# Eight-core adapter, attention and expert kernel: score products on 32-row quarters in pairs, a bias in three bf16 parts, new instruction orders, and casting transfers for the last two experts

## The chip, the cores and the metric

The kernel runs on all eight cores of one Trainium2 chip. Each core takes two of the sixteen samples, and no core waits for another. The metric is the device time of the slowest core in microseconds; lower is better. TensorE is called PE in the rows, VectorE DVE, ScalarE ACT, GpSimd POOL and SyncE SP.

## What is computed

A sample is a matrix x of 128 positions by 128 features. Cut to its stages, the reference is:

```
rotate pairs of features of x by theta, phi (sine, cosine)
h = gelu(x_rot @ down + b) ; y = x_rot + h @ (expert chosen by index, combined with up) ; layernorm
x2 = layernorm(y) * (1 + scale(t)) + shift(t)            # sinusoidal embedding of a step t
q, k, v = x2 @ Wq, Wk, Wv                                # 16 heads of 8 features
p = softmax(q k / sqrt(8) + bias[sample, head] + mask)   # 16 x 128 x 128 scores a sample
h2 = layernorm(x2 + (p v) @ Wo)
h3 = layernorm(h2 + W2 @ (u * sigmoid(1.702 u))),  u = W1 @ h2 + b1     # 512 wide
h  = normalize(h3 over positions) * gamma(style) + beta(style)
gates = top-2 of softmax(h @ router) over 8 experts
out = h3 + sum_e gates_e * (relu(h @ w1_e + b1_e) @ w2_e + b2_e)        # all 8 experts computed
```

All inputs and the output are float32. A product with 512-wide expert weights is computed as three bf16 products: high by high, high by low and low by high, where "high" is the value rounded to bf16 and "low" what is left of it.

## The kernel before

The program is written engine by engine. Each engine has a list of named steps in the order in which it runs them, written out by hand, and semaphores tie the steps together. A step's second number is the sample b (0 or 1), a piece, or a unit. `s` from 0 to 7 is a score set, four heads of one sample: sets 0 to 3 are sample 0, sets 4 to 7 sample 1. `n` from 0 to 15 is an expert unit, eight experts of sample 0 and then eight of sample 1.

- **Head.** `adapter_down`, `adapter_up` and `adapter_residual` make the adapter's output in PSUM. `stats(0, b)` and `moments(0, b)` take its mean and variance, `inverse_root(0, b)` the reciprocal root (on GpSimd, lines 403 and 406), `centred` and `scaled` the first layernorm. `stats(1, b)`, `inverse_root(1, b)` (on ScalarE) and `plain_normed(b)` the second. `turn_normed` transposes on TensorE, `modulated` writes x2T, `project_k`, `project_q`, `project_v` follow.
- **Attention.** `keys(b)` spreads k over four column blocks, one for each head of a set, with zeros elsewhere. `queries(0, g)` writes 32 rows of the query into a tile `q_g` that is zero in the other 96 rows, four instructions on ScalarE for sample 0 (line 562); for sample 1 one ScalarE copy and one GpSimd product do it (line 430). `masks(s)` puts the mask into a score bank, `scores(s)` adds the products of one set (line 889), `maxima(half, s)` adds the bias and takes row maxima on VectorE, `exps(half, s)` the exponentials on ScalarE, `transposes(s)` turns them on TensorE, `turned_high` and `turned_low` split them in bf16, `context(s)` multiplies them with the values.
- **Between attention and experts**, for each sample: `context_normed`, `context_scaled`, `turn_context`, `context_turned`, `attention_out`; `stats(2, b)`, `attended_normed`, `turn_ff`, `ff_in`; `ff_bias` (line 940, a float32 product of 4 rows that puts b1 into the bank), `ff_up`, `gate` (tanh), `ff_gated`, `ff_down`; `stats(3, b)`, `ff_normed`, `turn_style`; `stats(4, b)`, `style_mean`, `style_in`, `style_centred`, `mixture_in`, `mixture_high` and `mixture_low`, which gives the bf16 parts of the experts' input; then `router`, `route`, the gates.
- **Experts.** `expert_up(n)` is 12 products of 128x128, `hidden(n)` takes them out of the bank (even units ScalarE, odd VectorE), `hidden_high(n)` casts on ScalarE, `hidden_low(n)` subtracts (even GpSimd, odd VectorE), `expert_down(n)` is 12 products, `gated_sum(n)` adds on VectorE. `weights_high(e)` (ScalarE) and `weights2_high(e)` (VectorE) cast the two weights of an expert, `weights_low(e)` and `weights2_low(e)` subtract on GpSimd (lines 422 and 426).
- **Fillers.** `filler(bank, times)` multiplies a zero tile `idle` into a bank that nobody reads at that time (line 752). 161 of them stand in TensorE's list.

```python
pe.matmul(score_bank(s)[:, :], q_g[:, b, g, :], k_bd[:, b, :, :]..., start=False, stop=True)
pe.matmul(bank[:, lo * S:hi * S], ffb("b1_rows", FC), ffb("half_chunk", FC, ...), start=True, stop=False)
act.activation(q_g[rows, b, g, :], query_bank(b)[rows, :], ACT.Identity, scale=QSCALE, bias=bq_scaled[rows, :])
```

## Time and profile before

| | |
|---|---|
| median of three runs | 80.14 us (79.80 to 80.47) |
| the profiled execution | 79.8 us; the span of its slowest core 77.2 us |
| spans of the eight cores | 76.4 to 77.2 us |
| instructions | 2330 on a core |
| memory read | 8.1 MB a core |

The span runs from the first to the last instruction of a core; 2.6 us of the profiled execution lie around it. Rows of the page and of the trace's views are of that execution's slowest core. A line number in a row is that of the kernel before.

### The profile page before, as it was taken

The numbers are of one execution on the slowest core, as the hardware profiler recorded it, in microseconds if no ns is written. First come the engines' busy times: TensorE is split into PE (matmuls) and PEld (weight loads), VectorE is DVE, ScalarE is ACT, GpSimd is POOL, SyncE is SP. The second block draws the span as 40 slices with busy tenths as digits, with TensorE's granted clock in tenths as the row PEclk, the third lists the DMA queues.
The fourth block names the chain that finished last, engine by engine and source line by source line (L and its number), as shares of the span: only waits on it lengthen the run. The fifth ranks groups of instructions, "written<-read, shape, count | busy, mean of one in ns | idle before, by whom it ended". The sixth has DMA issues, their size and how long they took to land.

```text
span 77.1 us, 2330 instructions; the slowest of 8 cores (76.4 to 77.2 us)
## 1 busy us (share of the span) xinstructions
PE 72.0 (93%) x825; PEld 57.8 (75%) x825; DVE 58.8 (76%) x236; ACT 53.4 (69%) x146; POOL 41.7 (54%) x61
## 2 busy tenths in 40 slices
PE   3999999969999999999999999999999999979960
PEld 1327778754379985368979987998999999869940
DVE  3898559866969568877996588569699888799940
ACT  0627564499999897978995323799879889855300
POOL 3338047006600789992599789991992608441400
PEclk9999999999999999999999999999999999999999
DMA  0839999989999996100000000000000000010001
GB/s 14 178 109 256 269 283 323 247 276 318 324 338 368 361 304 221 38 4 0 0 9 0 0 0 0 0 9 0 0 4 9 0 0 0 0 43 0 0 0 38
DMA packets 3751, 8.37 MB, mean 109 GB/s; under 512 B 691, under 2 KB 2068, under 8 KB 3740
## 3 DMA queue, kind: packets, MB, share of 16 engines
q1 hardware_dynamic: 3552, 8.08, 34.2%
q10 hardware_dynamic: 188, 0.14, 0.8%
q8 instruction: 6, 0.10, 0.5%
q14 instruction: 5, 0.04, 0.2%
HBM read 8.09 MB, written 0.13 MB: 107 GB/s over the span
## 4 chain that ended last, share of the span: by engine, by line
PE 93%; DVE 2%; issue 1%
PE bank L752 24%; PE bank L889 9%; PE bank L1004 5%; PE bank L900 5%; PE bank L988 5%; PE bank L1006 5%; PE bank L990 5%; PE bank L989 5%; PE bank L1005 5%; PE bank L940 3%; PE bank L947 3%; PE bank L876 2%; PE bank L954 2%; PE bank L972 1%; PE bank L914 1%; PE bank L915 1%
## 5 line engine op out<-in xcount | busy, mean ns | idle before, releaser
L752 PE MATMUL bank<-idle 128*128 128x256 bf16 (+2 forms) x161 | 21.3, 274 | 1.2 <-DVE idle L1164 1.2
L752 PEld LDWEIGHTS bank<-idle 128*128 128x128 bf16 x161 | 13.2, 101 | 5.0 <-issue 2.8
L426 POOL TENSOR_TENSOR w_low<-w_sb,w_high 128x512 bf16<-128x512 f32 x8 | 9.6, 1205 | 7.9 <-DVE w_high L1465 7.9
L439 POOL TENSOR_TENSOR hide_low<-hide,hide_high 128x512 bf16<-128x512 f32 x8 | 9.2, 1158 | 8.2 <-ACT hide_high L647 8.1
L1004 PE MATMUL bank<-w_high,hide_high 128*128 128x128 bf16 x64 | 11.2, 219 | 0.6 <-DVE acc L1497 0.6
L1006 PE MATMUL bank<-w_high,hide_low 128*128 128x128 bf16 x64 | 11.2, 219 | 0.0
L1005 PE MATMUL bank<-w_low,hide_high 128*128 128x128 bf16 x64 | 11.2, 219 | 0.0
L988 PE MATMUL bank<-hT_high,w_high 128*128 128x128 bf16 x64 | 11.1, 219 | 0.0
L990 PE MATMUL bank<-hT_high,w_low 128*128 128x128 bf16 x64 | 11.1, 219 | 0.0
L989 PE MATMUL bank<-hT_low,w_high 128*128 128x128 bf16 x64 | 11.1, 219 | 0.0
L640 ACT ACTIVATE hide<-bank,mat_sb 128x128 f32<-128x128 f32 x32 | 9.1, 366 | 2.6 <-PE bank L990 1.5
L647 ACT ACTIVATE hide_high<-hide 128x512 bf16<-128x512 f32 x16 | 9.3, 630 | 1.4 <-DVE hide L1478 1.3
L583 ACT ACTIVATE probs<-negs,negmax 128x128 f32<-128x128 f32 x32 | 9.9, 390 | 0.0
L422 POOL TENSOR_TENSOR w_low<-w_sb,w_high 128x512 bf16<-128x512 f32 x8 | 9.3, 1187 | 0.3 <-ACT w_high L555 0.3
L889 PE MATMUL bank<-k_bd,q_g 128*128 128x512 f32 x16 | 8.2, 602 | 0.6 <-DVE k_bd L1330 0.6
L1347 DVE CUSTOM_DVE_ANT_0 negs<-bank,bias_sb 128x128 f32<-128x128 f32 x32 | 7.3, 287 | 1.2 <-PE bank L889 0.9
L1486 DVE SCALAR_TENSOR_TENSOR hide_low<-hide,hide_high 128x512 bf16<-128x512 f32 x8 | 7.2, 913 | 0.8 <-ACT hide_high L647 0.8
L1362 DVE TENSOR_TENSOR pT_low<-bank,pT_high 128x512 bf16<-128x512 f32 x8 | 5.4, 686 | 2.2 <-ACT pT_high L589 2.0
L1004 PEld LDWEIGHTS bank<-w_high,hide_high 128*128 128x128 bf16 x64 | 6.2, 98 | 1.1 <-issue 0.7
L988 PEld LDWEIGHTS bank<-hT_high,w_high 128*128 128x128 bf16 x64 | 6.3, 99 | 0.5 <-issue 0.3
L1497 DVE SCALAR_TENSOR_TENSOR acc<-bank,gates,acc 128x128 f32<-128x128 f32 x16 | 5.5, 346 | 1.4 <-PE bank L1006 1.3
L989 PEld LDWEIGHTS bank<-hT_low,w_high 128*128 128x128 bf16 x64 | 6.3, 98 | 0.0
(208 smaller groups left out, 177.0 us busy)
## 6 DMA issues: line engine op xcount, KB each, us to landing
w_sb<-in_experts SPq DMA_DIRECT2D x8, 512.0 KB, 15.4
bias_sb<-in_bias SPq DMA_DIRECT2D x4, 512.0 KB, 9.6
mat_sb<-in_flat SPq DMA_DIRECT2D x1, 516.0 KB, 13.8
mat_sb<-in_flat SPq DMA_DIRECT2D x3, 128.0 KB, 4.7
mat_sb<-in_flat SPq DMA_DIRECT2D x1, 192.0 KB, 5.4
mat_sb<-in_flat SPq DMA_DIRECT2D x1, 144.0 KB, 4.9
x_sb<-in_xT SPq DMA_DIRECT2D x1, 128.0 KB, 2.5
out<-acc SPq DMA_DIRECT2D x2, 64.0 KB, 2.2
```

The costliest lines, as they stand in the source:

```text
L422: pool.tensor_tensor(w1_low[:, e, :], w_sb[:, e, 0:FF], w1_high[:, e, :], ALU.subtract).then_inc(s_w_low, 1)
L426: pool.tensor_tensor(w2_low[:, e, :], w_sb[:, e, FF:], w2_high[:, e, :], ALU.subtract).then_inc(s_w2_low, 1)
L583: ins = act.activation(probs[:, b, h, :], negs[:, g, j, :], ACT.Exp, scale=-1.0, bias=negmax[:, b, h:h + 1])
L647: act.activation(hide_high[:, slot, :], hide[:, slot, :], ACT.Copy if on_act(n) else ACT.Relu).then_inc(s_high, 1)
L752: pe.matmul(bank, idle[:, 0:128], idle[:, 0:bank.shape[1]], start=True, stop=True)
L889: pe.matmul(score_bank(s)[:, :], q_g[:, b, g, :], k_bd[:, b, :, :].rearrange("p j k -> p (j k)"), start=False, stop=True).then_inc(s_score, 1)
L988: pe.matmul(bank[:, col], w1_high[:, e, col], hT_high[:, b, :], start=True, stop=False)
L989: pe.matmul(bank[:, col], w1_high[:, e, col], hT_low[:, b, :], start=False, stop=False)
L990: ins = pe.matmul(bank[:, col], w1_low[:, e, col], hT_high[:, b, :], start=False, stop=True)
L1004: pe.matmul(down_bank(n), hide_high[:, slot, tok], w2_high[:, e, col], start=(c == 0), stop=False)
L1005: pe.matmul(down_bank(n), hide_high[:, slot, tok], w2_low[:, e, col], start=False, stop=False)
L1006: ins = pe.matmul(down_bank(n), hide_low[:, slot, tok], w2_high[:, e, col], start=False, stop=(c == FC - 1))
```

## The change

The same result is computed. Ten things differ.

1. `scores` handles two sets in a call. Each product reads 32 rows of the query and 32 rows of the keys, where those rows lie (rows 0 to 31 and 32 to 63, or 64 to 95 and 96 to 127), and writes its own bank. The zero-padded `q_g` is gone; `query(b)` is one ScalarE instruction for each sample, and the GpSimd product (line 430) and a VectorE memset go.
2. b1 is split on GpSimd into three bf16 parts (`bias_split`, six small steps), and `ff_bias` is three bf16 products of 4 rows.
3. For experts 6 and 7 the highs of both weights come from a DMA issued by GpSimd that reads the loaded float32 tile and writes a bf16 tile (`cast(e)`). The ScalarE and VectorE casts of these two experts go.
4. The identity and the swap matrix are made by GpSimd (two affine selects), and their 128 KB transfer goes.
5. `inverse_root(0, b)` moves from GpSimd to ScalarE.
6. The product with the chosen expert's one-hot (`picked`) moves from GpSimd to VectorE.
7. The cosine comes from the sine's reduced angle; some small VectorE steps at the start are fewer.
8. `biased_out(0)` comes ahead of `biased_both(0)` on ScalarE, far earlier than before.
9. The filler tile is 128 columns wide and read repeatedly; there are 120 fillers in place of 161.
10. TensorE's, VectorE's, ScalarE's and GpSimd's lists are in new orders.

In the diff `SETS` names the pairs (0, 1), (2, 3), (4, 5) and (6, 7), and `CAST` is the experts 6 and 7.

```diff
-                pe.matmul(score_bank(s)[:, :], q_g[:, b, g, :], k_bd[:, b, :, :].rearrange("p j k -> p (j k)"), start=False, stop=True
-                          ).then_inc(s_score, 1)
+            def scores(first):
+                for s in SETS[first]:
+                    b, g = divmod(s, GROUPS)
+                    rows = slice(g * GR, (g + 1) * GR)
+                    pe.wait_ge(s_query, b + 1)
+                    pe.wait_ge(s_kbd, b + 1)
+                    pe.matmul(score_bank(s)[:, :], q_sb[rows, b, :], k_bd[rows, b, :, :].rearrange("p j k -> p (j k)"), start=False, stop=True
+                              ).then_inc(s_score, 1)
...
+                pe.wait_ge(p_split, 2)
+                for k, part in enumerate((b1_high, b1_mid, b1_low)):
+                    pe.matmul(bank[:, lo * S:hi * S], part[:, :], chunk[:, lo * S:hi * S], start=(k == 0), stop=False)
...
+            def cast(e):
+                pool.wait_ge(s_w[e], 16)
+                pool.dma_start(w_high[:, e, :], w_sb[:, e, :]).then_inc(s_cast[e], 16)
...
             def weights_low(e):
-                pool.wait_ge(s_w_high, e + 1)
+                if e in CAST:
+                    pool.wait_ge(s_cast[e], 16)
+                else:
+                    pool.wait_ge(s_w_high, e + 1)
...
+            def bias_split():
+                b1 = ffb("b1_rows", FC)
+                pool.wait_ge(s_piece["ffb"], 16)
+                pool.tensor_copy(chunk[:, :], ffb("half_chunk", FC)).then_inc(p_split, 1)
+                step(pool.tensor_copy(b1_high[:, :], b1))
+                step(pool.tensor_tensor(b1_rest[0][:, :], b1, b1_high[:, :], ALU.subtract))
...
             masks(0)
-            filler(P[7][:, 0:256], 2)
+            masks(1)
+            filler(P[7][:, 0:256], 1)
...
             mixture_in(0)
-            attended_normed(1)
             mixture_low(0)
             logits(0)
             logits_max(0)
+            attended_normed(1)
```

TensorE at the first score sets, before. `bank0` to `bank2` are the score banks, `bank3` and `bank4` take the transposed exponentials, `bank5` is filled by fillers:

```order
L889 MATMUL bank0<-k_bd,q_g 128x512
L876 MATMUL bank2<-maskneg,ident_bf 128x512
L844 MATMUL bank7<-mat_sb,x2T 128x128
L889 MATMUL bank1<-k_bd,q_g 128x512
L889 MATMUL bank2<-k_bd,q_g 128x512
L876 MATMUL bank0<-maskneg,ident_bf 128x512
L889 MATMUL bank0<-k_bd,q_g 128x512
L876 MATMUL bank1<-maskneg,ident_bf 128x512
L900 MATMUL bank3<-mat_sb,probs 128x128 x4
```

The same place after:

```order
L909 MATMUL bank0<-k_bd,q_sb 128x512
L909 MATMUL bank1<-k_bd,q_sb 128x512
L894 MATMUL bank2<-maskneg,ident_bf 128x512
L862 MATMUL bank7<-mat_sb,x2T 128x128
L770 MATMUL bank5<-idle 128x128 x12
L894 MATMUL bank0<-maskneg,ident_bf 128x512
L909 MATMUL bank2<-k_bd,q_sb 128x512
L909 MATMUL bank0<-k_bd,q_sb 128x512
L920 MATMUL bank3<-ident,probs 128x128 x4
```

Two sets stand side by side, and twelve fillers of 128 columns stand between the pairs.

TensorE from sample 0's last transpose (`turn_style(0)`, from the tile nrm4) to the first expert product, before:

```order
L959 MATMUL bank5<-mat_sb,nrm4 128x128
L752 MATMUL bank4<-idle 128x256 x4
L920 MATMUL bank6<-mat_sb,ctxv 128x128
L854 MATMUL bank7<-mat_sb,x2o 128x128
L752 MATMUL bank4<-idle 128x256 x5
L925 MATMUL bank7<-mat_sb,ctxT 128x128
L752 MATMUL bank4<-idle 128x256 x24
L963 MATMUL bank5<-mat_sb,hT 128x8
L929 MATMUL bank7<-mat_sb,nrm3 128x128
L752 MATMUL bank4<-idle 128x256 x3
L940 MATMUL bank6<-ffb_sb 128x256
L988 MATMUL bank0<-hT_high,w1_high 128x128
```

After:

```order
L980 MATMUL bank5<-ident,nrm4 128x128
L767 MATMUL bank4<-idle 128x256 x6
L940 MATMUL bank6<-ident,ctxv 128x128
L872 MATMUL bank7<-ident,x2o 128x128
L767 MATMUL bank4<-idle 128x256 x5
L945 MATMUL bank7<-mat_sb,ctxT 128x128
L767 MATMUL bank4<-idle 128x256 x6
L984 MATMUL bank5<-mat_sb,hT 128x8
L767 MATMUL bank4<-idle 128x256 x2
L1009 MATMUL bank0<-hT_high,w_high 128x128
```

36 fillers have become 19, and sample 1's `turn_ff` and `ff_bias` (L929 and L940 before) have moved behind the first two expert units.

GpSimd around sample 0's last two reciprocal roots (`var` and `rstd`), before:

```order
L422 TENSOR_TENSOR w1_low<-w_sb,w1_high 128x512 x2
L426 TENSOR_TENSOR w2_low<-w_sb,w2_high 128x512 x2
L403 TENSOR_SCALAR var<-mv 128x1
L406 TENSOR_TENSOR rstd<-var,neghalf 128x1
L426 TENSOR_TENSOR w2_low<-w_sb,w2_high 128x512 x2
L401 TENSOR_SCALAR var<-mv,ln_g2 128x1
L406 TENSOR_TENSOR rstd<-var,neghalf 128x1
L403 TENSOR_SCALAR var<-mv 128x1
L406 TENSOR_TENSOR rstd<-var,neghalf 128x1
```

After:

```order
L444 TENSOR_TENSOR w1_low<-w_sb,w_high 128x512
L455 TENSOR_TENSOR w2_low<-w_sb,w_high 128x512 x2
L448 DMA w_high<-w_sb 128x1024
L422 TENSOR_SCALAR var<-mv 128x1
L425 TENSOR_TENSOR rstd<-var,neghalf 128x1
L455 TENSOR_TENSOR w2_low<-w_sb,w_high 128x512
L444 TENSOR_TENSOR w1_low<-w_sb,w_high 128x512
L420 TENSOR_SCALAR var<-mv,ln_g2 128x1
L425 TENSOR_TENSOR rstd<-var,neghalf 128x1
L448 DMA w_high<-w_sb 128x1024
L422 TENSOR_SCALAR var<-mv 128x1
L425 TENSOR_TENSOR rstd<-var,neghalf 128x1
```

Each casting transfer is issued directly ahead of a reciprocal root for which VectorE waits.

## Rows read from the trace of the kernel before

**Rows 1.** The page: busy time of the engines, the chain by engine.

```profile
PE 72.0 (93%) x825; PEld 57.8 (75%) x825; DVE 58.8 (76%) x236; ACT 53.4 (69%) x146; POOL 41.7 (54%) x61
...
PE 93%; DVE 2%; issue 1%
```

**Rows 2.** Groups of TensorE's instructions by form: count, busy us, mean ns.

```profile
L752 PE MATMUL bank<-idle 128*128 128x256 bf16 x82 | 11.2, 273 | 0.0
L1004 PE MATMUL bank<-w_high,hide_high 128*128 128x128 bf16 x64 | 11.2, 219 | 0.6 <-DVE acc L1497 0.6
...
L889 PE MATMUL bank<-k_bd,q_g 128*128 128x512 f32 x16 | 8.2, 603 | 0.6 <-DVE k_bd L1330 0.6
```

**Rows 3.** The timeline of TensorE, first fillers, scores, biases: start us, us.

```profile
1.18 4.87 PE L752 MATMUL bank<-idle 128*128 128x512 bf16 x11 [1.18 <-DVE idle L1164]
...
17.13 1.10 PE L889 MATMUL bank<-k_bd,q_g 128*128 128x512 f32 x2 [0.60 <-DVE k_bd L1330]
...
18.57 1.88 PE L889 MATMUL bank<-k_bd,q_g 128*128 128x512 f32 x4
20.29 0.38 PE L876 MATMUL bank<-maskneg,ident_bf 128*128 128x512 bf16 x1
...
32.69 0.69 PE L940 MATMUL bank<-ffb_sb 4*128 4x256 f32 x2
33.31 0.66 PE L900 MATMUL bank<-mat_sb,probs 128*128 128x128 f32 x4
```

**Rows 4.** The timelines of GpSimd, VectorE and ScalarE ahead of the first exponentials.

```profile
10.93 0.57 POOL L406 TENSOR_TENSOR rstd<-var,neghalf 128x1 f32<-128x1 f32 x1
...
10.03 0.30 DVE L1301 BATCH_NORM_STATS2 st<-bank 128x6 f32<-128x128 f32 x1 [1.18 <-PE bank L787]
...
13.74 0.34 DVE L1310 TENSOR_SCALAR nrm<-nrm1b,mv,rstd 128x128 f32<-128x128 f32 x1 [0.19 <-ACT rstd L542]
...
13.12 0.28 ACT L540 ACTIVATE var<-mv,eps_one 128x1 f32<-128x1 f32 x1
13.44 0.20 ACT L542 ACTIVATE rstd<-var 128x1 f32<-128x1 f32 x1
...
16.57 1.51 ACT L562 ACTIVATE q_g<-bank,bq_scaled 32x128 f32<-32x128 f32 x4
18.09 1.28 ACT L503 ACT_TABLE_LOAD   x1
...
19.69 3.03 ACT L583 ACTIVATE probs<-negs,negmax 128x128 f32<-128x128 f32 x10
```

**Rows 5.** Groups of ScalarE's instructions in the attention.

```profile
L583 ACT ACTIVATE probs<-negs,negmax 128x128 f32<-128x128 f32 x32 | 9.9, 390 | 0.0
...
L555 ACT ACTIVATE w_high<-w_sb 128x512 bf16<-128x512 f32 x8 | 4.7, 622 | 0.0
L589 ACT ACTIVATE pT_high<-bank 128x512 bf16<-128x512 f32 x8 | 4.6, 589 | 0.2 <-PE bank L900 0.2
```

**Rows 6.** The timelines from the last exponentials' transposes to the first expert product.

```profile
39.30 0.60 ACT L589 ACTIVATE pT_high<-bank 128x512 bf16<-128x512 f32 x1
...
42.46 0.30 DVE L1301 BATCH_NORM_STATS2 st<-bank 128x6 f32<-128x128 f32 x1
...
43.82 2.78 PE L752 MATMUL bank<-idle 128*128 128x256 bf16 x24
...
45.92 0.83 DVE L1411 TENSOR_TENSOR hT_low<-hT,hT_high 128x128 bf16<-128x128 f32 x1
...
47.77 0.23 PE L988 MATMUL bank<-hT_high,w_high 128*128 128x128 bf16 x1
```

**Rows 7.** GpSimd's group of the second weights' lows.

```profile
L426 POOL TENSOR_TENSOR w_low<-w_sb,w_high 128x512 bf16<-128x512 f32 x8 | 9.6, 1203 | 7.9 <-DVE w_high L1465 7.9
```

**Rows 8.** The view of the expert weights' tile w_sb: its loads of 512 KB.

```profile
DMA to landing us min/median/max: 8.6/14.7/17.5
```

**Rows 9.** The timeline of VectorE: the last sum.

```profile
74.56 0.35 DVE L1497 SCALAR_TENSOR_TENSOR acc<-bank,gates,acc 128x128 f32<-128x128 f32 x1 [0.37 <-PE bank L1006]
```

More of the change, by code:

```diff
@@ L341, in _ @@
             sp.dma_start(x_sb[:, :, :].rearrange("p b s -> p (b s)"), xT).then_inc(s_x, 16)
-            load(sp, "turn")
             load(sp, "norm")
@@ L697, in _ @@
             gate(1)
-            turned_high(5)
             exps(0, 7)
@@ L1082, in _ @@
             residual_again(0)
-            context(4)
             transposes(6)
@@ L1130, in _ @@
             expert_down(4)
+            expert_up(7)
             router(1)
@@ new lines, in _ @@
+            dve.wait_ge(p_dve, at_n)
+            at_c1 = mark(dve.scalar_tensor_tensor(one[:, steps], whole[:, steps], -C1, ang[:, :], ALU.mult, ALU.add))
+            at_c3 = mark(dve.scalar_tensor_tensor(three[:, steps], whole[:, steps], -C3, vec("offset"), ALU.mult, ALU.add))
+            dve.wait_ge(p_dve, at_c1)
+            at_c2 = mark(dve.scalar_tensor_tensor(two[:, steps], whole[:, steps], -C2, one[:, steps], ALU.mult, ALU.add))
+            at_c = mark(dve.tensor_scalar(idc[:, :], idf[:, 0:NB], 0.0, float(E1 - 1), ALU.max, ALU.min))
@@ L1209, in _ @@
-            dve.wait_ge(p_dve, at_c1)
-            at_c2 = mark(dve.scalar_tensor_tensor(two[:, steps], whole[:, steps], -C2, one[:, steps], ALU.mult, ALU.add))
-            dve.tensor_scalar(onehot_v[:, :], idf[0:E1, 0:NB], vec("iota_p", rows=E1), None, ALU.is_equal).then_inc(p_hots, 1)
-            dve.wait_ge(p_dve, at_c2)
-            at_sum = mark(dve.tensor_tensor(four[:, steps], two[:, steps], three[:, steps], ALU.add))
-            dve.tensor_scalar(onehot_e[:, :], idc[0:E1, :], vec("iota_p", rows=E1), None, ALU.is_equal).then_inc(p_hots, 1)
```

465 lines of the change are left out of this document (234 added, 231 removed).

## Prediction

> **What bounds the kernel now.** Read the page first [rows 1]. TensorE is busy 93% of the span, and the chain that ended last is 93% TensorE. That looks like a kernel bound by its products. The groups by form [rows 2] correct this: the filler L752, which computes nothing, has 82 instructions of 256 columns, busy for 11.2 us, and there are 79 more of 128 and 512 columns. The filler tells where TensorE would otherwise wait for somebody, so its place in the timeline is where the other engines set the pace. From here on a filler of 256 columns is counted at 0.11 us, since 24 of them take the time from 43.82 to 46.44, and one of 128 columns at half of that, 0.055 us [rows 6].
>
> I then cut the span at four points of sample 0, to see which stage is bound by what:
> - to 19.69 us, ScalarE's first exponentials [rows 4];
> - from there to 42.46 us, VectorE's `stats(4, 0)`, the last layernorm of sample 0 [rows 6];
> - from there to 47.77 us, the first expert product [rows 6];
> - from there to 74.56 us, VectorE's last sum, and 2.6 us until the output has landed [rows 9].
>
> The last stage is a real stream of products: TensorE has no fillers there but two, and what goes out of its list comes off the time. The first three are chains through several engines, with fillers laid under them. In these three the time falls only where a chain gets shorter; a filler taken out gives nothing by itself.
>
> **The change part by part.** Times below are places in the profiled span, 77.2 us long.
>
> *To the first exponentials.* Before, `stats(0, 0)` is at 10.03, one reciprocal root on GpSimd is two instructions, the second 0.57 us long, and takes 0.86 us with its gap; the second layernorm's `plain_normed(0)` is at 13.74; the queries take ScalarE from 16.57 to 18.08, a table load until 19.37, the exponentials start at 19.69 [rows 4]. In the new order `down_rotated(0)` stands ahead of the long steps on VectorE and `adapter_down(0)` right behind the first fillers, and followed through with the same durations, `stats(0, 0)` comes at 9.3 (0.7 less). The root on ScalarE is 0.52 us from its start at 13.12 to the end of its second instruction [rows 4]: 0.3 less. `scaled(0)`, `stats(1, 0)` and `moments(1, 0)` follow with fewer steps of others between them (0.6 less). That puts `plain_normed(0)` at 12.1 and x2T, the keys and the first score product some 2.0 us ahead: the product from 17.13 [rows 3] to 15.1. On ScalarE four queries (1.5 us) become one of 0.36. The table load then starts at about 15.5 in place of 18.09, and the first exponentials at 17.0: **2.7 us less**.
>
> *The attention.* ScalarE is what TensorE waits for here. What stands in its list until `turned_high(7)`, at 39.30 before [rows 6], is worked out from starts: an exponential follows the last by 0.29 (ten take 3.03 [rows 4]), so 32 are 9.4; eight transposed highs at 0.5 are 4.0, five casts of weights at 0.52 are 2.6 (busy 4.6 and 4.7 for eight of each [rows 5]), and seven small ones 2.3. That is 18.3 of the 20.2 us from 19.69 to 39.90, so it waits 1.9. After, two of those five casts stand behind `turned_high(7)`, 17.3 us are left.
>
> The waits depend on the **paired scores**. A float32 product of 512 columns is two passes of 0.43 us: four passes fill 18.57 to 20.29 [rows 3], so a pair of sets costs 1.72 us. Two things happen to it. First, a product on fewer rows costs something of its own: `ff_bias`, two passes of 256 columns on 4 rows, should take 0.43 by that pace and takes 0.62, from 32.69 to 33.31 [rows 3]. So an excursion from 128 rows and back costs 0.19. Second, the two products use different rows of the array and different banks. Nothing in this trace shows whether they run side by side. The bounds are none of it (1.72 + 0.19 = 1.91 us a pair) and all of it (0.86 + 0.19 = 1.05). I take the middle case, as an assumption: the passes are issued in order, first set's first and second, second set's first and second, and a pass does not start on rows that still work, so only the two in the middle overlap. That is three passes, 1.29, and 1.48 with the excursion, 0.24 less than now. The score pairs then shift the chain little, and ScalarE's waits come to 2.2 us: it must wait once for `transposes(0)`, which now stands behind two full pairs and twelve fillers. So `turned_high(7)` ends at 17.0 + 17.3 + 2.2 = 36.5. From there to `stats(4, 0)` it is 2.56 now (39.90 to 42.46 [rows 6]); the 15 and 4 fillers ahead of `context(7)` and `turn_style(0)` shrink to 5 ahead of `context(7)`, VectorE still has two `turned_low` and `ff_normed` to do, I take 2.3. **`stats(4, 0)` at 38.8, 3.7 us less than 42.46.**
>
> The Trainium skill speaks on both sides here. "TensorEngine Tiling (Array Packing)", Tiling Modes, says that changing the mode drains the engine; by that rule, the 0.19 us above agrees. "TensorE: Matmul & The Clock Gate", Part 3, says that products on different row groups start some 4 ns apart and that four of 32 rows and 512 columns ran 3.07 times as fast; that is the case "all of it", a rival below.
>
> *The biases.* Three bf16 passes of 256 columns are 0.33 by the filler's 0.11, and 0.19 for the excursion makes 0.52 against 0.62: 0.1 us each, four times. The GpSimd work for it waits for the small table that lands late; the nearest small GpSimd instructions take about 0.3, so six cost about 2 us, in a stretch in which GpSimd now waits 7.9 us in all for VectorE's casts [rows 7]. That covers it; without that cover it is up to 2 us on `inverse_root(2, 0)`.
>
> *From `stats(4, 0)` to the experts.* Now 5.31 us (42.46 to 47.77). `mixture_low(0)` is at 45.92 and takes 0.83 [rows 6]: it stands behind sample 1's `stats(2, 1)` and `attended_normed(1)`, and TensorE spends 24 fillers on that and then `turn_ff(1)` and a bias. After, nothing of sample 1 stands between but `stats(2, 1)` and `moments(2, 1)`, and the two TensorE steps stand behind two expert units. The chain is: statistics 0.5, root 0.9 with its turn on GpSimd, `mixture_in` 0.4, `mixture_high` beside it, `mixture_low` 0.5 to 0.8, and sums to 2.5; TensorE's own list there is 19 fillers (2.1) and six short products (0.9), 3.0. I take **3.1: 2.2 us less**.
>
> *The expert stream*, 26.8 us from 47.77 to 74.56. It takes in `turn_ff(1)`, two fillers and a bias (0.9 more), loses two fillers (0.2), and the changed order of units can take up the waits that are left in it; one of 0.6 stands ahead of L1004 [rows 2]. Nothing of 384 products goes away. I take 26.5. The casts of experts 6 and 7 take 1.04 off ScalarE and 0.8 off VectorE, both outside of the chain by now, so they count for nothing here.
>
> *The casting transfers.* No row shows one. For the engine that issues, the price lies between nothing and one of GpSimd's own large steps, 1.2 us [rows 7]. Two stand ahead of roots, but with 1.2 us for each low GpSimd reaches the first at about 34 and the root's statistics come at 36, so it is covered. For the landing, the loads of 512 KB took 8.6 to 17.5 us with the queues full [rows 8]; less than 8.6 is likely, since all loads are issued by 15 and have landed when the casts are issued, at 34 and 41. They are first needed some 12 and 6 us later, and only the second could be short, by 2.6. I take no cost, and keep 1.4 for the range. The Trainium skill ("DMA: Bandwidth & Descriptors", Anatomy of one DMA) gives a fixed 2.0 us and 436 GB/s for a transfer of this kind, an estimate of 3.2 us for 512 KB, well inside.
>
> **Sum.** 38.8 + 3.1 + 26.5 + 2.6 = 71.0 us of span against 77.2, 6.2 less. The median is 2.9 above the profiled span (80.14 against 77.2; the execution itself was 79.8), so **73.9 us**. A check from the other side, TensorE's list alone: 39 fillers of 256 and 3 of 128 columns fewer are 4.5, one cold filler of 512 more is 0.4 back, scores give 1.0, biases 0.4: 5.5 us. The two sums differ by 0.7, which is how much waiting must go along with the fillers.
>
> **The rivals.**
> - *The pairs run one behind the other.* Each costs 1.91. That is 1.7 us more on TensorE than I took, of which two pairs lie on the chain ahead of `transposes(0)` and before `attention_out(0)`: 0.8. **74.7.** For it: the excursion already costs in the rows, and the two passes of a float32 product are an oddity. Against: separate rows and banks.
> - *All of it runs side by side.* A pair is 1.05; by the same way 0.8 less: **73.1.**
> - *GpSimd is late.* Issuing takes 1.2 us each, or GpSimd's shifted lows (1.2 us each [rows 7]) stand ahead of a root: two more of them lie ahead of `inverse_root(4, 0)`. 1.4 us at `stats(4, 0)` and behind: **75.3.**
> - *The fillers taken out turn into waits.* The head is as early as I say, but the attention's chain was bound by the sum of small latencies, and `stats(4, 0)` comes at 40.5 and the first expert product 3.8 later: **76.4.** For it: each of my chains is a best case.
> - *TensorE's clock falls* where it now waits in place of filling. The granted clock is 1.00 in all stretches, yet the first eleven fillers of 512 columns fill 4.87 us, 0.44 each [rows 3] and not the 0.22 of the later fillers' pace, which is what 1.2 in place of 2.4 GHz costs. Some 4 us of products at the lower level: 2 us, **75.9.**
> - *The casting transfers land late.* `weights_low(6)` waits in GpSimd's list with all later lows behind it, and TensorE needs it about 16 us after the issue. A landing over 15 us delays the end by the excess; slower than before needs 22 us. **81.5.** 17.5 was seen only on full queues.
>
> **How the numbers follow.** Forecast 0.36, one behind the other 0.20, side by side 0.12, GpSimd late 0.12, fillers to waits 0.12, clock 0.04, late landing 0.04. The range for 8 in 10 goes from the fast case less 0.9 to the slow ones and the uncovered 1.4: 72.2 to 77.2. A measurement of this kernel tells about 1% (0.8 us) from no change. Only the late landing lies beyond that on the slow side, and the gap between 76.4 and 79.3 gets a small share: faster 0.94, same 0.02, slower 0.04.
>
> **What would show it.** In the changed profile: the first exponentials near 17.0; second set's score product starting with or 0.43 behind the first's (side by side, or the middle case), or 0.86 behind (serial); `stats(4, 0)` near 38.8; the first expert product 3.1 behind; 26.5 us of unbroken products; the two cast DMAs landing ahead of 46. I am wrong if the fillers' places show idle TensorE in place of an earlier next product, if GpSimd's roots wait for its own lows, or if the 27 us at the end grow.

## The result and the profile after

The changed kernel ran in 77.98 us (median of four executions, 77.69 to 78.46) against 80.31 for the kernel before on the same chip: a ratio of 0.972, 95% interval 0.965 to 0.980. Another six executions, later on, gave a median of 77.44. Of the ten, eight lie between 77.16 and 78.46 and two at 73.43 and 73.88. Medians below are of all executions, since the long ones are the effect itself here; a ratio leaves out executions more than 1.5% above their kernel's fastest.

Two things came out of one kernel, then, and each core's span in the first profiled execution shows them side by side:

```profile
core 1: 72.3 us, clock 0.997
core 2: 75.9 us, clock 0.955
core 3: 71.1 us, clock 1.000
core 4: 75.1 us, clock 0.955
...
core 6: 70.8 us, clock 1.000
core 7: 75.6 us, clock 0.977
```

Cores 0 and 5, left out above, are at 71.8 and 71.2 us with a clock of 1.000. Five cores lie within 1.3 us of the forecast's sum of 71.0; three are 4 to 5 us longer, and the slowest sets the time. The page of core 2 shows the busy shares against [rows 1], the chain, and in `PEclk` (tenths of the full clock in 40 slices) where the clock fell:

```profile
PE 69.6 (92%) x788; PEld 55.3 (73%) x788; DVE 57.6 (76%) x233; ACT 52.3 (69%) x145; POOL 44.2 (58%) x66
...
PEclk9999999999999999975559999999999999999999
...
PE 10%; DVE 4%; issue 3%; DVEq 0%
```

The chain in this page can be followed back only some 15 us from the end, so its 10% doesn't compare with the 93% of before and says nothing of the fall.

What precedes the fall is read from three timelines. First GpSimd's on core 4 (start us, us, instruction, idle before it and what ended that), where `bias_split` begins with L408:

```profile
23.59 0.60 POOL L408 CAST chunk<-ffb_sb 4x512 bf16<-4x512 f32 x1 [2.80 <-DMA ffb_sb<-in_flat]
...
26.88 1.15 POOL L455 TENSOR_TENSOR w_low<-w_sb,w_high 128x512 bf16<-128x512 f32 x1
28.00 2.25 POOL L444 TENSOR_TENSOR w_low<-w_sb,w_high 128x512 bf16<-128x512 f32 x2
...
31.86 0.23 POOL L422 TENSOR_SCALAR var<-mv 128x1 f32<-128x1 f32 x1
```

GpSimd waits 2.80 us for the small table of the biases, 24 KB, issued at 9.80 on SP's queue; everything behind it in its list is late. On core 6 the same L408 starts at 21.62. Next VectorE on core 4, and the same cast on core 6:

```profile
27.37 3.17 DVE L1492 CAST w_high<-w_sb 128x512 bf16<-128x512 f32 x1
```
```profile
27.36 1.32 DVE L1492 CAST w_high<-w_sb 128x512 bf16<-128x512 f32 x1
```

A cast that takes 0.42 us alone (the median of the six) ends at 30.54, right behind GpSimd's three lows, which follow each other without a gap and are through at 30.25. The Trainium skill, "SBUF — State Buffer", SBUF: two separate sides, says that VectorE in a mode with two ports and GpSimd share a port pair as an exclusive lock, and that whoever is second fully blocks for the whole instruction of the first. The block agrees, but the 3.17 us are longer than that rule gives: the low that ran when the cast began was through at 28.03, and the cast waited for two more. TensorE, on core 4 and then on core 6:

```profile
28.24 1.13 PE L909 MATMUL bank<-k_bd,q_sb 32*128 32x512 f32 x4
31.02 0.28 PE L961 MATMUL bank<-chunk,b_high 4*128 4x256 bf16 x1 [1.65 <-DVE negmax L1374]
...
35.22 2.02 PE L968 MATMUL bank<-h2T,mat_sb 128*128 128x128 f32 x8
```
```profile
28.23 1.13 PE L909 MATMUL bank<-k_bd,q_sb 32*128 32x512 f32 x4
29.16 0.28 PE L961 MATMUL bank<-chunk,b_high 4*128 4x256 bf16 x1
```

The maxima behind that cast are late, TensorE sits idle for 1.65 us, and then its clock falls. The windows of core 4 (busy us and count of PE, PEld, DVE, ACT, POOL, then the granted clock):

```profile
28.00:32.00 4.00, 2.35 (x15) 1.10 (x15) 3.97 (x14) 1.74 (x5) 3.54 (x5) 0.97 0.49 170
32.00:36.00 4.00, 4.00 (x26) 3.21 (x26) 2.81 (x16) 2.39 (x7) 3.52 (x5) 0.50 0.01 2
36.00:40.00 4.00, 4.00 (x27) 3.99 (x27) 2.03 (x5) 2.53 (x7) 1.41 (x2) 0.68 0.35 66
```

0.50 is the lower of the two levels, 1.2 of 2.4 GHz. The loss of core 4 against core 6 splits at the first bias product: 31.02 against 29.16 is 1.9 us of lateness; from there to the end it is 44.1 against 41.6, 2.4 us for the clock. On core 7 the table is later still (L408 at 25.08) and the loss takes another way: the cast meets nothing (0.42), but `inverse_root(2, 0)` has its result at 34.1, TensorE waits 3.94 us ahead of `turn_ff(0)`, and the granted clock is 0.95 in 32 to 36 us and 0.62 in 36 to 40:

```profile
34.64 0.33 PE L949 MATMUL bank<-ident,nrm 128*128 128x128 f32 x1 [3.94 <-DVE nrm L1337]
```

Not all of the time need be this table's. In six of the ten executions the slowest core has a clock of 0.908 to 0.910 (75.8 to 76.6 us). Such cores still occur with the table early, and the one trace of such a core, in another kernel, shows a long fall in the head (further down). In five of these six executions the longest of the cores at 0.954 or 0.955, the clock of cores 2 and 4 above, ends at 74.9 to 75.4, so that without the cores at 0.91 the time would have been some 0.4 to 1.3 us less. In the sixth, that of 78.46 us, the next core is at 73.1.

The profiled execution of 73.43 us has no core on which L408 starts behind 22.4, and all eight clocks are 1.00. It shows what the change does when the table comes less late (core 0, span 71.5; GpSimd still waits 1.44 us for it here, and the VectorE cast beside its lows takes 2.10 us):

```profile
8.78 0.30 DVE L1328 BATCH_NORM_STATS2 st<-bank 128x6 f32<-128x128 f32 x1 [0.47 <-PE bank L805]
11.88 0.35 DVE L1337 TENSOR_SCALAR nrm<-nrm1b,mv,rstd 128x128 f32<-128x128 f32 x1
39.21 0.29 DVE L1328 BATCH_NORM_STATS2 st<-bank 128x6 f32<-128x128 f32 x1
41.50 0.29 DVE L1438 TENSOR_TENSOR hT_low<-hT,hT_high 128x128 bf16<-128x128 f32 x1
69.22 0.35 DVE L1524 SCALAR_TENSOR_TENSOR acc<-bank,gates,acc 128x128 f32<-128x128 f32 x1 [0.51 <-PE bank L1027]
```
```profile
15.57 1.28 ACT L528 ACT_TABLE_LOAD   x1
17.42 2.44 ACT L600 ACTIVATE probs<-negs,negmax 128x128 f32<-128x128 f32 x8
36.72 0.60 ACT L606 ACTIVATE pT_high<-bank 128x512 bf16<-128x512 f32 x1 [0.26 <-PE bank L920]
```
```profile
0.98 4.38 PE L767 MATMUL bank<-idle 128*128 128x512 bf16 x12 [0.98 <-DVE idle L1183]
15.45 1.22 PE L909 MATMUL bank<-k_bd,q_sb 32*128 32x512 f32 x4 [0.60 <-DVE k_bd L1357]
16.60 0.39 PE L894 MATMUL bank<-maskneg,ident_bf 128*128 128x512 bf16 x1
36.90 0.28 PE L961 MATMUL bank<-chunk,b_high 4*128 4x256 bf16 x1
37.33 0.18 PE L933 MATMUL bank<-v_high,pT_high 128*128 128x9 bf16 x1
41.98 0.22 PE L1009 MATMUL bank<-hT_high,w_high 128*128 128x128 bf16 x1
```

```profile
L767 PE MATMUL bank<-idle 128*128 128x256 bf16 x43 | 7.0, 273 | 0.0
L909 PE MATMUL bank<-k_bd,q_sb 32*128 32x512 f32 x16 | 4.6, 636 | 0.6 <-DVE k_bd L1357 0.6
```
```profile
L455 POOL TENSOR_TENSOR w_low<-w_sb,w_high 128x512 bf16<-128x512 f32 x8 | 9.3, 1172 | 10.2 <-DVE w_high L1492 10.2
L600 ACT ACTIVATE probs<-negs,negmax 128x128 f32<-128x128 f32 x32 | 10.3, 390 | 1.2 <-DVE negmax L1374 1.2
```

The groups answer to [rows 2], [rows 7] and [rows 5]: 39 fewer fillers of 256 columns, the score products busy for 4.6 us in place of 8.2 though each takes 636 ns for 603, GpSimd waiting longer than before ahead of this group (10.2 us for 7.9), ScalarE's exponentials now waiting for maxima. The timelines answer to [rows 3], [rows 4], [rows 6] and [rows 9], in this order: `stats(0, 0)` from 10.03 to 8.78, `plain_normed(0)` from 13.74 to 11.88, the first exponentials from 19.69 to 17.42, `stats(4, 0)` from 42.46 to 39.21, the first expert product from 47.77 to 41.98, the last sum from 74.56 to 69.22.

### The profile page after: what moved, and what is told of

Its sections match the earlier page's. It is cut to its first block and busy times, and to the rows that moved or that the text cites. A ratio compares the mean times of both kernels' runs of the same rounds, so it can differ in the third digit from the quotient of the medians.

```text
span 75.9 us, 2256 instructions; the slowest of 8 cores (70.8 to 75.9 us)
## 1 busy us (share of the span) xinstructions
PE 69.6 (92%) x788; PEld 55.3 (73%) x788; DVE 57.6 (76%) x233; ACT 52.3 (69%) x145; POOL 44.2 (58%) x66
## 5 line engine op out<-in xcount | busy, mean ns | idle before, releaser
L767 PE MATMUL bank<-idle 128*128 128x256 bf16 (+1 forms) x55 | 12.2, 350 | 1.0 <-DVE idle L1183 1.0
L463 POOL TENSOR_TENSOR hide_low<-hide,hide_high 128x512 bf16<-128x512 f32 x8 | 10.4, 1303 | 4.4 <-ACT hide_high L664 4.4
L444 POOL TENSOR_TENSOR w_low<-w_sb,w_high 128x512 bf16<-128x512 f32 x8 | 9.6, 1210 | 0.0
L767 PEld LDWEIGHTS bank<-idle 128*128 128x128 bf16 x55 | 5.7, 113 | 4.6 <-issue 2.9
L1011 PEld LDWEIGHTS bank<-hT_high,w_low 128*128 128x128 bf16 x64 | 6.3, 98 | 0.0
L1027 PEld LDWEIGHTS bank<-w_high,hide_low 128*128 128x128 bf16 x64 | 6.2, 98 | 0.0
```

What stands on the lines that cost most here:

```text
L444: pool.tensor_tensor(w1_low[:, e, :], w_sb[:, e, 0:FF], w1_high[:, e, :], ALU.subtract).then_inc(s_w_low, 1)
L463: pool.tensor_tensor(hide_low[:, slot, :], hide[:, slot, :], hide_high[:, slot, :], ALU.subtract).then_inc(s_low_pool, 1)
L767: pe.matmul(bank.rearrange("p (r c) -> p r c", c=128), idle[:, :], idle[:, :].unsqueeze(1).to_broadcast([128, bank.shape[1] // 128, 128]), ...
L1011: ins = pe.matmul(bank[:, col], w1_low[:, e, col], hT_high[:, b, :], start=False, stop=True)
L1027: ins = pe.matmul(down_bank(n), hide_low[:, slot, tok], w2_high[:, e, col], start=False, stop=(c == FC - 1))
```

## The experiments

### The small table early, late, or not needed

The first was the direct one: the table loaded ahead of the experts.

```diff
+            load(sp, "ffb")
             for e in range(2):
                 sp.dma_start(w_sb[:, e, :], experts[e]).then_inc(s_w[e], 16)
...
             load(sp, "late")
-            load(sp, "ffb")
```

> The small table of the feed-forward biases is loaded ahead of the first two experts instead of behind the late matrices; nothing else changes. Theory A (GpSimd's bias_split waits for this table on some cores, all that stands behind it in GpSimd's list comes late, TensorE waits 1.5 us or more near 30 us and its granted clock then falls for some 7 us): L408 starts at once on every core, no core shows a granted clock under 0.97, all spans lie at 70.5 to 73, the time is 74.5 (73.7 to 75.3). Theory B (the cores at 75 to 76.6 are slow for another reason, such as the traffic of the transfers or an engine's own speed on that core): some cores stay at 75 or more and the time at 77.5 to 78.5, with L408 early. Theory C (the table's wait costs its own delay, and the clock is only a companion): spans come down by the delay of 1 to 2 us, to 73.5 to 74.5, with the clock still falling on some core, time 76 to 76.5.

Measured: 73.87 us (seven executions, 72.95 to 78.27), ratio 0.919 (0.913 to 0.924). In the profiled execution L408 waits for no transfer on any core, spans are 70.2 to 72.0. Theory A's time holds. Its "no granted clock under 0.97" does not: in two of the seven executions two cores stand at 0.91 and near 76 us. In four others one or two cores are at 0.976, 1 to 1.8 us longer. Both are looked at further down. The cores with an undisturbed clock (0.99 or above; "undisturbed cores" from here on) have spans of 70.5 us in the mean, against 71.3 in the second series of the changed kernel, on another chip.

Undoing the split of the biases, with the table as late as in the changed kernel:

```diff
-            bias_split()
...
-                pe.wait_ge(p_split, 2)
-                for k, part in enumerate((b1_high, b1_mid, b1_low)):
-                    pe.matmul(bank[:, lo * S:hi * S], part[:, :], chunk[:, lo * S:hi * S], start=(k == 0), stop=False)
+                pe.wait_ge(s_piece["ffb"], 16)
+                pe.matmul(bank[:, lo * S:hi * S], ffb("b1_rows", FC), ffb("half_chunk", FC, lo * S, (hi - lo) * S), start=True, stop=False)
```

> The bias split is undone alone: GpSimd's six steps are gone, TensorE takes the float32 table directly in one product as before, the table still arrives late. Theory A: GpSimd's list behind is 2.6 us earlier on every core and waits for no table, so no core shows a granted clock under 0.97; TensorE pays 0.05 to 0.25 us more for each of its bias products, spans 71 to 73, time 74.7 (74 to 75.5). Theory B: 77.5 to 78.5 as before. If instead the split itself gave the gain of the edit, the undisturbed cores here are 0.5 us or more longer than 71.5.

74.02 us (four executions, 73.36 to 78.21), ratio 0.916 (0.910 to 0.923), spans 70.5 to 71.5. The late table costs no wait when only TensorE needs it, at 28.5 us. The ratios, 0.916 without the split and 0.919 with it, leave its own gain open. The undisturbed cores tell it: they are at 71.1 us in the mean here, against 70.5 with the split and the early table on the same chip. Two later pairs of kernels say the same: 71.6 against 70.9, and 71.5 against 71.1. So with the table in time the split is worth about half a microsecond.

The suspected cost, made larger:

```diff
             load(sp, "late")
+            sp.dma_start(w_sb[:, 2, :], experts[2]).then_inc(s_w[2], 16)
             load(sp, "ffb")
-            for e in range(2, E):
+            for e in range(3, E):
```

> The suspected cost made larger: the table is loaded one expert tile (512 KB, some 1.5 to 2 us of transfer) later. Theory A: L408 starts at 24 to 27 us on every core, seven or eight cores instead of one to four show a granted clock of 0.91 to 0.96 and spans of 75 to 77, the time is 79 (78.3 to 80.5). Theory B: the number of slow cores stays as it is, one to four, and the time within 0.5 of 77.98. Theory C: 79.5 to 80 with the same number of cores of low clock.

78.49 us (four executions, 78.37 to 78.83), and in each execution four to six of the eight cores at 74.7 to 77.0, where the changed kernel has none to four. The direction and the time are theory A's, the count is under it, and so is the lateness: the split began at 22.7 to 25.0 us. Within the profiled execution the cores sort themselves by TensorE's wait ahead of its first bias product: at 0.22 to 0.60 us no fall follows near 33 us (cores 0, 2, 4 and 7), at 1.15, 1.90 and 2.14 us it does (cores 6, 5 and 3). Core 1 (76.1 us, clock 0.909) is another case: its table came as late as 25.01, TensorE didn't wait there, and its clock had fallen long before.

### Is it the idleness, or the lateness?

The wait filled, on the changed kernel and then on the one with the later table:

```diff
             scores(6)
+            filler(spare(1), 24)
             ff_bias(0)
```

> The table stays late and GpSimd's list with it; 24 filler products of 128 columns (about 1.35 us by the filler row: 7 in 0.55 us) stand ahead of TensorE's first bias product, in the place where it waited 1.65 us on the late cores. If TensorE's idleness is what takes the clock, the late cores with this gap keep a granted clock above 0.97 and end at 72 to 73.5 instead of 75 to 76, and undisturbed cores lose 0.8 to 1.3 us; cores that are late at another place (the rstd of inverse_root(2,0)) may still fall. Time 76 (75 to 77.5). If lateness alone costs the 4 us, the late cores stay at 75 to 76 or go to 77 and the time is 78 to 79.

75.42 us (four executions, 74.96 to 75.83), no execution near 78, all spans 71.4 to 73.9. But in the execution with a trace L408 started at 22.6 at the latest, so it showed no late core at work. Hence the same with every core later:

> The table one expert tile later still, as in the run that made the suspected cost larger (there 3 of 8 cores of the profiled execution fell to 0.50 near 33 us, after TensorE had waited 1.15 to 2.14 us ahead of its first bias product, and all four executions gave 78.4 to 78.8), and the 24 fillers stand in that wait. GpSimd's list is as late as there on every core; only TensorE's idleness is taken away. If the idleness takes the clock: the cores whose L409 starts at 23.2 us or later show a granted clock of 1.00 from 28 to 40 us and spans of 72 to 74, time 76 (75.3 to 77). If the lateness itself makes the loss, through another wait: time 78 to 79 and those cores at 75 or more with the clock at 1.00.

The time was 79.31 us (four executions, 76.02 to 79.93), which by my own number speaks for lateness. The cores tell more. Cores 6 and 7, on which GpSimd waited 3.43 us for the table, kept their clock and ended at 73.9 and 74.1. Core 7 here and core 3 of the kernel with the later table and no fillers are nearly twins, first the one without fillers, then the one with:

```profile
31.86 0.28 PE L962 MATMUL bank<-chunk,b_high 4*128 4x256 bf16 x1 [2.14 <-DVE negmax L1375]
...
35.79 2.02 PE L969 MATMUL bank<-h2T,mat_sb 128*128 128x128 f32 x8
```
```profile
30.00 1.51 PE L771 MATMUL bank<-idle 128*128 128x128 bf16 x24
32.36 0.28 PE L962 MATMUL bank<-chunk,b_high 4*128 4x256 bf16 x1 [0.85 <-DVE negmax L1376]
...
35.75 1.11 PE L969 MATMUL bank<-h2T,mat_sb 128*128 128x128 f32 x8
```

VectorE's cast took 3.65 and 3.81 us, so GpSimd and VectorE did the same. The eight products L969 took 2.02 us with a clock of 0.50 and 1.11 us with 1.00; from the bias product to the end it is 44.7 us on the one and 41.7 on the other. So 3.0 us of the loss is the clock, and it goes away when fillers shorten the wait from 2.14 to 0.85 us. On cores 1 and 2 of the same execution GpSimd waited 4.9 and 4.7 us; TensorE waited 2.81 and 2.50 us ahead of `turn_ff(0)`, where the fillers don't stand, and they fell in 36 to 40 us and ended at 77.9 and 76.5; these made the time. Core 4 (74.1 us, clock 0.977) fell briefly in 8 to 16 us, in the head. Both parts are real: a lateness of 1.5 to 2 us, and 2.4 to 3 us of clock.

### What the pairing of the scores gives

```diff
-                    rows = slice(g * GR, (g + 1) * GR)
+                    rows = slice(0, GR)
```

> As the one with 14 head fillers, but both products of a pair read the same 32 rows (of group 0), so that they can't run side by side; this computes wrong scores for the other groups and the same amount of work. If the pair's gain lies in its two products standing in different rows: a pair takes 1.7 to 1.9 us on TensorE instead of 0.93 to 1.15, four times 0.8 = 3.2 us more TensorE time, of which the first pair's 0.8 is wholly on the path and of the others a half or more, spans 72.8 to 74.3, time 75.8 (75 to 77). If the 32 rows alone make the gain (shorter products): a pair stays at 1.15 or below and the time within 0.4 of the run with 14 head fillers.

Both products read the rows of group 0, so the other groups' scores are left out. A pair took 1.89 us, from 16.56 to the next product at 18.45, against 1.15 in different rows (15.45 to 16.60, above):

```profile
16.56 1.95 PE L909 MATMUL bank<-k_bd,q_sb 32*128 32x512 f32 x4 [0.60 <-DVE k_bd L1357]
18.45 0.39 PE L894 MATMUL bank<-maskneg,ident_bf 128*128 128x512 bf16 x1
```

So the gain lies in the different rows, nearly all of it. But the time, 81.89 us (ten executions, 80.32 to 88.87), is 6 us over my number. The windows of core 0 show where the rest went:

```profile
24.00:28.00 4.00, 3.92 (x41) 2.87 (x39) 3.21 (x10) 3.99 (x11) 2.81 (x5) 1.00 0.99 349
28.00:32.00 4.00, 4.00 (x56) 3.06 (x55) 2.77 (x20) 2.68 (x10) 2.72 (x3) 0.74 0.57 224
32.00:36.00 4.00, 4.00 (x20) 2.48 (x19) 2.21 (x12) 2.57 (x7) 2.48 (x4) 0.83 0.02 4
```

The clock fell on all eight cores, on core 0 with TensorE busy 3.92 and 4.00 of 4 us; why it fell there stays open. The one core that kept 1.000 in one of the executions had a span of 74.8, 3.8 above the undisturbed 71, which is the direct price of four serial pairs (3.0 by the rows) and a little more.

### What the casting transfers give

```diff
-        CAST = (6, 7)
+        CAST = ()
...
             weights_high(5)
+            weights_high(6)
+            weights_high(7)
...
             turned_low(7)
+            weights2_high(6)
             ff_normed(0)
+            weights2_high(7)
```

> As the one with 14 head fillers, but the highs of the last two experts are cast by ScalarE (2 x 0.52 us behind expert 5's, ahead of style_in(0)) and VectorE (2 x 0.42 us), and the two casting transfers are gone from GpSimd's queue. If ScalarE's list bounds the stretch from 36 to 40 us (there it waited 0.34 us ahead of style_in(0)), style_in(0) comes 0.7 us later and with it the first expert product: time 0.5 to 1.0 us above the one with 14 head fillers. If TensorE's fillers hide it or the 2 x 0.84 us of issue on GpSimd were as dear: within 0.3 us of it.

78.66 us (four executions, 76.7 to 80.8), ratio 0.959 (0.956 to 0.961), against 0.920 for the one with the same fillers and the transfers. That is 3 us, three times what I expected at most (the medians, 78.66 and 73.9, are 4.8 apart). VectorE on core 0:

```profile
37.04 1.15 DVE L1492 CAST w_high<-w_sb 128x512 bf16<-128x512 f32 x1
38.10 0.40 DVE L1337 TENSOR_SCALAR nrm<-bank,mv,rstd 128x128 f32<-128x128 f32 x1
38.42 1.06 DVE L1492 CAST w_high<-w_sb 128x512 bf16<-128x512 f32 x1
```

It is the meeting with GpSimd again, ahead of `ff_normed(0)`:

```profile
36.74 1.16 POOL L455 TENSOR_TENSOR w_low<-w_sb,w_high 128x512 bf16<-128x512 f32 x1
37.86 1.33 POOL L444 TENSOR_TENSOR w_low<-w_sb,w_high 128x512 bf16<-128x512 f32 x1
```

Here the first cast waited for one low only: it ended at 38.19, 0.29 behind the end of the low that ran when it began, and the next low took 1.33 us for 1.15. TensorE waits 0.81 us for `ff_normed(0)` and its clock falls, to 0.68 in 40 to 44 us. Then I moved VectorE's two casts behind `gate_out(0)`:

> The early table and 12 fillers at the start; the last two experts' highs cast by the engines, ScalarE's two as in the earlier experiment, VectorE's two moved from both sides of ff_normed(0) to behind gate_out(0). There VectorE's casts took 1.15 and 1.06 us instead of 0.42, each beside GpSimd's products for the lows, ff_normed(0) began at 38.10 and TensorE waited 0.81 us for it. If this meeting of VectorE and GpSimd made the loss of 3 us and more: ff_normed(0) back at 37.0 to 37.5, no wait of TensorE ahead of turn_style(0), no fall of the clock near 40 us, and 0 to 1 us left for ScalarE's list, time 73.9 to 74.9. If ScalarE's list makes it: the time stays at 76.5 to 77.

78.01 us (six executions, 77.01 to 81.8), ratio 0.969. `ff_normed(0)` was back right behind `turned_low(7)`, yet nothing was won: at their new place the two casts took 2.34 us beside GpSimd's lows, TensorE waited 1.53 us for `ff_gated` behind them and 0.53 us for the turned context, which ScalarE writes, and on core 3 TensorE was busy only 2.47 of 4 us in 48 to 52, with a clock of 0.61 behind. Cores whose clock held were at 72.9 us in the mean, 2 us longer than with the transfers. My theory that one place made the loss falls: at both places that I tried, the casts met GpSimd's lows. How much of the loss is VectorE's two casts and how much is ScalarE's was not separated; no kernel had ScalarE's alone.

### The second fall, in the head

On core 3 of the early-table run the clock was 0.50 in 12 to 14 us, after a wait of 0.57 us at 5.2. Two more fillers there:

```diff
-            filler(P[7][:, :], 12)
+            filler(P[7][:, :], 14)
```

> The early table, and 14 instead of 12 filler products at the very start of TensorE's list (0.43 us more at the full clock). In the run with the early table, core 3 ran the 12 fillers at the full clock, was through at 5.21 us, then waited 0.57 us for the one-hots (to 5.78), and its granted clock was 0.50 in 12 to 14 us (span 72.0 against 70.2 to 71.0 on the others, which had no such wait). Theory A (idle TensorE, at the head too, is followed by a fall of the clock): no core with 0.976 or 0.91 any more, spans 70.2 to 71.5, times of all runs 73 to 73.8, median 73.3, and no run near 78. Rival: on the cores whose fillers ran slower the two more delay the head by up to 0.8 us, spans 71.3 to 72, time 74.3.

73.9 us (six executions, 73.55 to 77.78), ratio 0.920 (0.917 to 0.922): no better, and core 0, which now had no wait, fell all the same. My theory A falls; a fall in the head needs no idle moment at 5 us. The float32 biases with these fillers:

> The float32 bias products (no split on GpSimd, the table late as in the changed kernel) with the 14 head fillers. If the split of the bias gains what its products say (0.05 to 0.25 us each, three of four in the bound stretches), this is 0.1 to 0.5 us slower than the one with 14 head fillers and the early table: 73.7. If GpSimd's 2.6 us ahead of the rest matters more: equal or 0.2 to 0.3 faster, 73.1. No core under a granted clock of 0.97 in either case.

74.5 us (seven executions, 73.96 to 78.75), ratio 0.925 (0.922 to 0.927), with a core at 0.91 in three of the seven: half a microsecond slower, and the falls no rarer. The only trace that holds a core at 0.91 is that of the kernel with the later table, core 1. Its clock was 0.88 in 8 to 12 us, 0.50 in all of the next 12, of which this is the first window, and 0.91 in 24 to 28:

```profile
12.00:16.00 4.00, 4.00 (x19) 2.62 (x19) 1.81 (x8) 0.96 (x5) 0.00 (x0) 0.50 0.98 314
```

In the four kernels with an early table, or none on GpSimd, and the change's thin head (few fillers between its steps), 8 of 24 executions had such a core. Ahead of `style_hidden()` the kernel before has 23 filler products of 256 columns (8, 3 and 12, from 6.8 to 11.6 us) where the changed one has 7 (1, 2, 1 and 3), and in 47 of 48 executions of the kernel before every core was at 0.99 or above. So fillers went back in there:

```diff
             adapter_down(0)
-            filler(P[7][:, 0:256], 1)
+            filler(P[7][:, 0:256], 3)
             chosen_weights()
```

(and 2 to 4 ahead of `combined()`, 1 to 2 ahead of `adapter_up(0)`, 3 to 5 ahead of `style_hidden()`).

> The early table, 12 fillers at the start, and seven more filler products of 256 columns (0.75 us at the full clock) spread over TensorE's stretch from 6 to 11 us (3, 4, 2 and 5 instead of 1, 2, 1 and 3). That more fillers ahead of this stretch don't stop the fall of the clock near 11 us is measured; the kernel before has 8, 3 and 12 fillers in this stretch and shows no such fall in 15 runs. Theory H (the stretch is too thin in wide products): no core at 0.976 or 0.91 from the head, all spans 70.5 to 71.8, no run near 78, median 73.3. Rival (these cores fall for what lies ahead, their fillers at the full clock from the start): falls stay as often (about one core in eight by 1.3 us, some runs at 78), and 0.3 to 0.75 us are added: 74.3.

73.98 us (six executions, 73.54 to 74.5), ratio 0.923 (0.918 to 0.928).

> The float32 bias products (no split on GpSimd) with the seven fillers spread over the head. By theory H no core falls in the head, and the time is that of the early-table kernel with the same fillers within 0.4 us: 73.5. By its rival: 74.3 with some runs at 78.

74.5 us (73.52 to 75.13), ratio 0.920 (0.915 to 0.925).

> Three instead of seven more fillers in the head (2, 3, 1 and 4). Theory H: fewer falls than with none and more than with seven, cost 0 to 0.3 us, median 73.6. Rival: as many falls as with none.

73.69 us (73.02 to 74.13), ratio 0.917 (0.912 to 0.922), the best median of all, if not by a margin that its interval can tell from the early table alone, and with no execution near 78. The three have 18 executions and no core at 0.91. They all ran on one chip and the four thin ones on two others; that the chip makes the difference is not excluded, but the kernel with the later casts, with the thin head on the same chip as the three, had a core at 0.893 and 79.9 us in two of its six executions. Short falls (cores at 0.974 to 0.977, 1 to 1.7 us longer) remain in three or four of six executions of each, with seven more fillers as with three. Theory H agrees with the long falls and not with the short ones; what sets off a short one stays open. The cores whose traces show a fall in the head with 12 first fillers had run these fast (in 4.05 to 4.39 us, where others took up to 5.30), but cores that took 4.11, 4.37 and 4.38 with the same head did not fall.

Last, the changed kernel once more:

> The changed kernel once more, unaltered, for the share of its slow cores that fall in the head near 11 us and of those that fall near 33 us. By the theory of the late table: time 77.7 to 78.5, in every execution one to four cores at 75 to 76.6; the cores at 0.95 in the profiled one have L408 at 23.2 us or later and TensorE idle 1.1 us or more near 30 us or near 33 us. A core at 0.976 without a late L408 is one that fell in the head, at 72 to 73.

77.44 us (73.43 to 78.14): two executions, the profiled one and one more, had no late core. My "in every execution" was wrong, and that gave the trace that the rows of the section above come from. Its loss-free executions are where the kernel with the early table is.

## Why the prediction was wrong, point by point

The forecast was 73.9, the range 72.2 to 77.2, and 77.98 lies above both. In the two executions without a late core the same kernel gave 73.43 and 73.88, and with the table early a median of 73.87.

- *The step that failed* is this, on the biases: "The GpSimd work for it waits for the small table that lands late ... in a stretch in which GpSimd now waits 7.9 us in all for VectorE's casts [rows 7]. That covers it". I held the split against the old timetable. By that one it fits even on core 4: GpSimd's two lows L444 start at 28.00 there, and the same lows (L422) at 28.04 in the trace of before. But everything around them had moved up by 2.5 to 3 us, and a VectorE cast and a root that the chain needs now stand where the lows still were. I had the row for it: loads issued in this stretch took 8.6 to 17.5 us [rows 8], so one issued near 10 could land at 27. I used that row for the casting transfers, where it didn't apply, and not for this one, where it did. The bound I wrote, "up to 2 us on `inverse_root(2, 0)`", was the lateness (1.9 us measured at the bias product), and it went into no rival and not into the range. In its place the runs showed a wait of up to 4.12 us of GpSimd for the table, and behind it a wait of TensorE of 1.15 to 3.94 us with a fall of the clock, on three of the eight cores.
- *The clock rival* had the right place to look at and a chance of 0.04, from a granted clock of 1.00 in all stretches before. But the change took out fillers in two places, and with fillers put back it held there, in the wait of the late cores and, for the long falls, in the head. Priced at 2 us, it cost 2.4 to 3 us behind the late table, on top of the lateness that sets it off, and some 5 us where it fell in the head, a place that the prediction doesn't name. I had a late GpSimd and the clock as separate rivals (75.3 and 75.9); on the late cores they are one chain, 1.9 and 2.4. The head's falls are also why two of seven executions with the early table still took 77.9 and 78.27.
- *The head*: 8.78 for 9.3, 11.88 for 12.1, the table load at 15.57 for 15.5, the score product at 15.45 for 15.1, the exponentials at 17.42 for 17.0. Right within some 0.5.
- *The pairs*: I took 1.48 us from a middle case. It is 1.15, the case "all of it" with 0.1 more. The rule of the Trainium skill, "TensorE: Matmul & The Clock Gate", Part 3, that products on different row groups run at once, was the better guide; the trace agrees (1.89 in the same rows, 1.15 in different ones). It gave no time on the path beyond the forecast: `stats(4, 0)` came at 39.21 for 38.8, since the last transposed high ended at 37.3 for 36.5. The rival had half of what serial pairs cost on the chain (0.8 of 1.7 us); the run with the same rows puts all of it there, 3.8 us of span for 3.0 of pairs, on the one core whose clock held.
- *The biases*: three passes take 0.43 us to the next product (36.90 to 37.33), for 0.52. By the ratios, the kernel without the split was 0.2 us faster than its partner with the early table, 0.4 slower with 14 head fillers, and 0.2 faster with the spread ones; by the medians it was 0.2, 0.6 and 0.5 us slower, and by the undisturbed cores 0.5, 0.7 and 0.5. Its gain is near the 0.4 us that I took in TensorE's list; the loss came from what it did to GpSimd's list.
- *`stats(4, 0)` to the first expert product*: 2.77 for 3.1. *The stream*: 27.24 for 26.5, the term with the largest error on an undisturbed core: the steps that I listed add up to 27.5, and I took off 1.0 for waits of which the rows showed 0.6. *The tail*: 2.3 for 2.6. The span is 71.5 for 71.0, and what lies outside of it 1.9 for 2.9; two errors that cancel.
- *The casting transfers*: landing in 3.1 to 3.3 us, issue 0.64 to 0.84, no cost, as I took it. (The estimate by the Trainium skill, "DMA: Bandwidth & Descriptors", Anatomy of one DMA, 3.2 us, agrees.) That the casts which they replace "count for nothing here" was wrong: undoing the transfers costs 3 us. I counted busy time, and VectorE's casts beside GpSimd's lows took 1.15 and 1.06 us for 0.42; ScalarE's share is open.

```profile
w_high<-w_sb POOLq DMA_DIRECT2D x2, 256.0 KB, 3.1
```

Two sums of rivals don't come out as written: 1.7 and 0.7 us put "fillers turn into waits" at 76.3 and not 76.4, and a landing of 22 us, 7 over 15, gives 80.9 and not 81.5. Neither changes the forecast.

## What to carry to other kernels

When a step is put on an engine that has waits, look up when its input lands at the latest, on every core, and read what stands behind it in that engine's list: the waits must lie behind the late start, not ahead of it. Where fillers have been taken out so that the chain just closes, price a delay twice, as its own length and as the granted clock that TensorE's idleness may cost (here 1.9 and 2.4 to 3 us). Where single cores fall, compare the cores that don't: here they show half a microsecond that the ratios hide. And in a kernel of eight cores a wait that depends on a transfer need only be long on one.

## What the runs showed of the hardware

- A VectorE cast of 0.42 us that began beside the first of three GpSimd lows without a gap took 3.17, 3.65 and 3.81 us: it ended behind the third, not behind the one that ran. In another place a cast that began beside the first of two took 1.15 us and ended behind that one. What decides between the two stays open.
- TensorE's clock fell with TensorE busy 3.92 and 4.00 of 4 us (scores in the same rows, core 0), right behind four passes on 32 rows and 36 products of 9 columns.
- One transfer of 24 KB, issued at 9.80 and 11.78 us behind larger ones on the same queue, released its waiter at 23.59 and 25.08 us; on the other cores of the same execution the waiter began between 21.62 and 23.50.
